# The sheaf stage of a four-layer graph network: its small network in row and column groups, and what surrounds it

## The edit

The network's first layer takes four groups of 32 rows, with the ends turned four tiles at a time (2 transposes for 8); its second layer writes four column groups, and its result goes through ScalarE (with the bias) and two transposes back. The squares go from VectorE to ScalarE. All indices are made at once, the ring holds four batches, and the gather loop is unrolled. The one-hot of the sums compares 16-bit values in pairs. `front` loads the first layer's weights four times, and the second bias into a column.

```diff
-                load(m.mlp1[:, 0:64], w1.rearrange("h k -> k h"))
...
+                for j in range(0, P, 2 * D):
+                    load(m.mlp1[j:j + 2 * D, 0:64], w1.rearrange("h k -> k h"))
+                    load(m.mlp1[j:j + D, 64:P], w1[:, D:2 * D].rearrange("h k -> k h"))
+                    load(m.mlp1[j + D:j + 2 * D, 64:P], w1[:, 0:D].rearrange("h k -> k h"))
...
-                    load(m.mlp_b2[:, k * D:(k + 1) * D], a["L3_gnn_b2"][None, :].to_broadcast([P, D]))
+                for k in range(8):
+                    load(m.mlp_b2[k * D:(k + 1) * D, :], a["L3_gnn_b2"][:, None])
...
-            gather(nc, m, pool, m.node20, idx, ring, idx_s, gathered, TB, total // 2)
+            pool.wait_ge(idx_s, 1)
+            for n in range(total):
+                if n >= DEEP:
+                    pool.wait_ge(ends_s, n - DEEP + 1)
+                for j in range(TB):
+                    t = n * TB + j
+                    pool.indirect_dma_start(ring[:, n % DEEP, j, :], None, m.node20,
+                                            bass.IndirectOffsetOnAxis(ap=idx[:, t:t + 1], axis=0)).then_inc(gathered[n % DEEP], 16)
...
             def spread_hots(n, h):
                 wait(dve, used, n - 1)
-                nc.vector.tensor_tensor(hot[:, h], slot_field(m, n * TB, TB, LO)[:, :, None].to_broadcast([P, TB, P]),
-                                        m.iota_row[:, None, :].to_broadcast([P, TB, P]), ALU.is_equal).then_inc(hot_s, 1)
+                shape = [P, TB // 2, P, 2]
+                low16 = lo16[:, bass.ds(n * TB, TB)].rearrange("q (a t) -> q a t", t=2)
+                nc.vector.tensor_tensor(hot[:, h], low16[:, :, None, :].to_broadcast(shape), iota2[:, None, :, :].to_broadcast(shape),
+                                        ALU.is_equal).then_inc(hot_s, 1)
...
-                if inside(n + 2, total):
-                    indices(n + 2, h)
...
-                dve.wait_ge(v_s, 2 * n + 2)
-                link(nc.vector.tensor_tensor(flat(vec), v_ps[:, :, :], m.mlp_b2[:, None, :].to_broadcast([P, TB, 2 * D]), ALU.add))
-                link(nc.vector.tensor_tensor(sq[:, :, :, :], vec[:, :, :, :], vec[:, :, :, :], ALU.mult))
-                nc.vector.tensor_reduce(norm[:, :, :], sq[:, :, :, :], AX.X, ALU.add).then_inc(norm_s, 1)
+                dve.wait_ge(square_s, n + 1)
+                nc.vector.tensor_reduce(norm[:, :, :], square[:, :, :, :], AX.X, ALU.add).then_inc(norm_s, 1)
...
+                act.wait_ge(vt_s, n + 1)
+                nc.scalar.activation(vec_t[:, :], vt_ps, ACT.Identity, bias=m.mlp_b2[:, 0:1]).then_inc(vec_t_s, 1)
+                act.wait_ge(v_s, n + 1)
+                nc.scalar.activation(square[:, :, :, :].rearrange("q t a d -> q t (a d)"), v_ps[:, :, :], ACT.Square).then_inc(square_s, 1)
...
-                for c in range(0, TB * P, 512):
-                    nc.tensor.matmul(hid_ps[:, c:c + 512], m.mlp1[:, :], ends_t[:, c:c + 512], start=True, stop=True).then_inc(hp_s, 1)
...
+                for q in range(4):
+                    rows = slice(32 * q, 32 * q + 32)
+                    last = nc.tensor.matmul(hid_ps[:, q, 0:2 * P], m.mlp1[rows, :], ends_t[rows, :], start=True, stop=True)
...
+            def vectors(n):
+                for q in range(4):
+                    if q % 2 == 0:
+                        pe.wait_ge(hid_s, 2 * n + q // 2 + 1)
+                    last = nc.tensor.matmul(vt_ps[32 * q:32 * q + 32, :], m.mlp2[:, :], hid[:, q, :], start=True, stop=True,
                                             skip_group_check=True)
+                last.then_inc(vt_s, 1)
+
+            def turned_back(n):
+                pe.wait_ge(vec_t_s, n + 1)
+                wait(pe, unit_s, n)
+                for g in range(2):
+                    last = nc.tensor.transpose(v_ps[:, 4 * g:4 * g + 4, :].rearrange("q t c -> q (t c)"), vec_t[:, g * P:(g + 1) * P],
+                                               m.ident[:, :])
                 last.then_inc(v_s, 1)
```

More of the change, by code:

```diff
@@ L179, in _ @@
                 w1, w2 = a["L3_gnn_W1"], a["L3_gnn_W2"]
-                load(m.mlp1[:, 0:64], w1.rearrange("h k -> k h"))
-                load(m.mlp1[0:D, 64:P], w1[:, D:2 * D].rearrange("h k -> k h"))
-                load(m.mlp1[D:2 * D, 64:P], w1[:, 0:D].rearrange("h k -> k h"))
+                for j in range(0, P, 2 * D):
+                    load(m.mlp1[j:j + 2 * D, 0:64], w1.rearrange("h k -> k h"))
+                    load(m.mlp1[j:j + D, 64:P], w1[:, D:2 * D].rearrange("h k -> k h"))
+                    load(m.mlp1[j + D:j + 2 * D, 64:P], w1[:, 0:D].rearrange("h k -> k h"))
                 for k in range(2):
@@ L1285, in one_hot @@
                                    m.iota_row[:, None, :].to_broadcast([P, HB, P]), ALU.is_equal)
[L1288 to L1298, removed]
 def attention_rows(nc, m):
@@ L1894, in sheaf_messages @@
 def sheaf_messages(nc, m):
-    total = NT // TB
+    total, DEEP = NT // TB, 4
     with ExitStack() as ctx:
         sb, ps, sem = makers(nc, ctx, "sh")
-        idx, ring, low = sb("idx", [P, 2, TB], I32), sb("ring", [P, 2, TB, HW]), sb("low", [P, 2, TB * P], FP16)
-        hot, hot_t = sb("hot", [P, 2, TB, P], BF16), sb("hot_t", [P, TB * P], BF16)
-        ends, ends_t, hid = sb("ends", [P, 2, TB, 2, D]), sb("ends_t", [2 * D, TB * P]), sb("hid", [P, TB * P])
+        idx, ring, low = sb("idx", [P, NT], I32), sb("ring", [P, DEEP, TB, HW]), sb("low", [P, 2, TB * P], FP16)
+        hot, hot_t = sb("hot", [P, 2, TB // 2, P, 2], BF16), sb("hot_t", [P, TB * P], BF16)
+        lo16, iota2 = sb("lo16", [P, NT], BF16), sb("iota2", [P, P, 2], BF16)
+        ends, ends_t = sb("ends", [P, 2, TB, 2, D]), sb("ends_t", [P, 2 * P])
+        hid, vec_t = sb("hid", [P, 4, 2 * P]), sb("vec_t", [P, 2 * P])
+        square = sb("square", [P, TB, 2, D])
         vec, sq, swap = sb("vec", [P, TB, 2, D]), sb("sq", [P, TB, 2, D]), sb("swap", [P, TB, 2, D])
@@ L1904, in sheaf_messages @@
         rest, three, both = sb("rest", [P, TB, D]), sb("three", [P, 2, TB, 3 * D], BF16), sb("both", [P, 2, TB, 2, D])
-        xd, et_ps, hid_ps = ps("xd", [P, TB, HW]), ps("et_ps", [2 * D, TB * P]), ps("hid_ps", [P, TB * P])
+        xd, turned, hid_ps = ps("xd", [P, TB, HW]), ps("turned", [P, 2, 2 * P]), ps("hid_ps", [P, 4, 512])
+        et_ps, vt_ps = turned[:, 0, :], turned[:, 1, :]
         v_ps, sums = ps("v_ps", [P, TB, 2 * D]), ps("sums", [P, 512])
-        gathered, loaded = [[sem("gathered0")], [sem("gathered1")]], [sem("loaded0"), sem("loaded1")]
+        gathered, loaded = [sem(f"gathered{k}") for k in range(DEEP)], [sem("loaded0"), sem("loaded1")]
         names = ("idx_s", "hot_t_s", "hot_s", "xd_s", "ends_s", "et_s", "ends_t_s", "hp_s", "hid_s", "v_s", "vec_s", "norm_s",
-                 "root_s", "three_s", "kept_s", "used", "chain")
+                 "root_s", "three_s", "kept_s", "used", "chain", "low_s", "vt_s", "vec_t_s", "unit_s", "square_s")
         (idx_s, hot_t_s, hot_s, xd_s, ends_s, et_s, ends_t_s, hp_s, hid_s, v_s, vec_s, norm_s, root_s, three_s,
-         kept_s, used, chain) = map(sem, names)
+         kept_s, used, chain, low_s, vt_s, vec_t_s, unit_s, square_s) = map(sem, names)
         block = ctx.enter_context(nc.Block())
-        LINKS = 17
+        LINKS = 14
         shape = [P, TB, 2, D]
@@ L1932, in _, with far_hots @@
         def _(dve):
[L1933 to L1938, removed]
+            def far_hots(q, j):
+                n, h = 4 * q + j, j % 2
+                dve.wait_ge(loaded[h], (2 * q + j // 2 + 1) * 16)
                 wait(dve, xd_s, n)
@@ L1943, in spread_hots, with gather_ends @@
                 wait(dve, used, n - 1)
-                nc.vector.tensor_tensor(hot[:, h], slot_field(m, n * TB, TB, LO)[:, :, None].to_broadcast([P, TB, P]),
-                                        m.iota_row[:, None, :].to_broadcast([P, TB, P]), ALU.is_equal).then_inc(hot_s, 1)
-            def gather_ends(q, h):
-                n = 2 * q + h
-                dve.wait_ge(gathered[h][0], (q + 1) * 16 * TB)
+                shape = [P, TB // 2, P, 2]
+                low16 = lo16[:, bass.ds(n * TB, TB)].rearrange("q (a t) -> q a t", t=2)
+                nc.vector.tensor_tensor(hot[:, h], low16[:, :, None, :].to_broadcast(shape), iota2[:, None, :, :].to_broadcast(shape),
+                                        ALU.is_equal).then_inc(hot_s, 1)
+            def gather_ends(q, k):
+                n, h = 4 * q + k, k % 2
+                dve.wait_ge(gathered[k], (q + 1) * 16 * TB)
                 dve.wait_ge(xd_s, n + 1)
-                nc.vector.tensor_copy(ends[:, h, :, 0, :], ring[:, h, :, 0:D])
-                nc.vector.tensor_copy(coef[:, h, :], ring[:, h, :, D])
+                nc.vector.tensor_copy(ends[:, h, :, 0, :], ring[:, k, :, 0:D])
+                nc.vector.tensor_copy(coef[:, h, :], ring[:, k, :, D])
                 nc.vector.tensor_copy(ends[:, h, :, 1, :], xd[:, :, 0:D]).then_inc(ends_s, 1)
@@ L1956, in gather_ends, with turn @@
```

(71 more changed lines are left out.)

## The program it belongs to

```python
def reflection(a, b):
    h = jax.nn.relu(jnp.concatenate([a, b], axis=1) @ W1.T + b1)      # 32 -> 64
    return h @ W2.T + b2                                              # 64 -> 16

def householder(v):
    vn = v / jnp.maximum(jnp.linalg.norm(v, axis=1, keepdims=True), 1e-12)
    return jnp.eye(d)[None] - 2.0 * vn[:, :, None] * vn[:, None, :]
xs, xd = x[src], x[dst]
F_s, F_d = householder(reflection(xs, xd)), householder(reflection(xd, xs))
L_sd = -jnp.einsum('eki,ekj->eij', F_s, F_d)
coef = deg_inv_sqrt[src] * deg_inv_sqrt[dst]
msg_s = coef[:, None] * jnp.einsum('eij,ej->ei', L_sd, xd)
msg_d = coef[:, None] * jnp.einsum('eji,ej->ei', L_sd, xs)
out = x - jnp.zeros_like(x).at[src].add(msg_s) - jnp.zeros_like(x).at[dst].add(msg_d)
return jax.nn.relu(out)
```

## Where the time went without the edit

| what | value |
|---|---|
| median of 3 runs | 7855.04 us (7853.08 to 7856.96) |
| the profiled execution | 7873.43 us, span 7871.5 us |
| first and last gather issue of the sheaf stage | 6148.65 us; the last few near 7268 us |
| 6200 to 7200 us, inside the stage: busy TensorE, VectorE, GpSimd, ScalarE | 952.15, 884.33, 764.99, 265.71 us |
| granted TensorE clock in that stretch | 0.50 of full speed |
| last source rows copied in by VectorE (batch 103) | 7272.16 us |
| VectorE one-hot of 16-bit values in pairs, 128x1024, in another stage (adj_hot) | 685 ns each |
| weight loads in `front`: last issue; TensorE counting ends; VectorE still at work | 88.05 us; about 109 us; to 120 us |

### One profiled run, no edit

The page is one execution under the profiler, slowest core; times in us unless marked ns, Lnnn a source line. Parts: engine busy times, 40 slices in busy tenths (PEclk is TensorE's granted clock), DMA queues, the critical chain, the costliest instruction groups (busy, mean ns, idle before and its releaser), DMA issues. The chain is left out here.

```text
span 7871.5 us, 120571 instructions
## 1 busy us (share of the span) xinstructions
PE 5694.0 (72%) x33629; PEld 3861.3 (49%) x33630; DVE 5882.8 (75%) x11473; ACT 1618.2 (21%) x2693; POOL 4350.0 (55%) x4159
## 2 busy tenths in 40 slices
PE   5444444644446888886999994655497799999999
PEld 4333334544444555554555552344243566666555
DVE  8666663933336999998999998999200688888998
ACT  1111110100003555552222221342000122222000
POOL 3777777777775777773777774000000577777000
PEclk7555555555557999998999997899798555555999
DMA  4222223311123333342111110221546212222000
GB/s 137 61 65 63 64 64 95 94 38 37 37 42 54 84 83 83 84 80 43 44 44 43 44 44 19 82 107 51 218 176 242 36 32 32 32 32 29 0 0 1
DMA packets 488002, 514.23 MB, mean 65 GB/s; under 512 B 250028, under 2 KB 393268, under 8 KB 477819
## 3 DMA queue, kind: packets, MB, share of 16 engines
q1 hardware_dynamic: 344410, 446.64, 18.6%
q0 software_dynamic: 132160, 43.32, 6.3%
q10 hardware_dynamic: 11232, 21.73, 0.9%
HBM read 415.02 MB, written 96.22 MB: 65 GB/s over the span
## 5 line engine op out<-in xcount | busy, mean ns | idle before, releaser
L1297 POOL DMA_INDIRECT sh_ring<-node,sh_idx x832 | 856.5, 1029 | 1488.9 <-DVE sh_idx L1934 1230.1
L1546 POOL DMA_INDIRECT slots<-sm_rec,sm_row x832 | 899.0, 1081 | 385.3 <-issue 208.9
L1373 POOL DMA_INDIRECT mx_ring<-node,mx_idx x832 | 862.4, 1037 | 320.1 <-issue 223.2
L948 POOL DMA_INDIRECT mid_ring<-typed,mid_idx x832 | 874.6, 1051 | 259.7 <-issue 253.3
L570 POOL DMA_INDIRECT slots<-rank_staged,rank_row_i x800 | 829.7, 1037 | 284.4 <-issue 261.7
L520 PE MATMUL rank_found<-rank_next_sb,rank_hot_hi_t 25*125 25x128 f32 x1600 | 374.3, 422 | 616.4 <-ACT rank_next_sb L498 612.7
L1656 PE MATMUL sm_sums<-sm_both,sm_hot 128*128 128x512 f32 x1664 | 787.7, 596 | 0.4 <-DVE sm_both L1577 0.2
L1153 PE MATMUL mid_sums<-mid_ring,mid_hot_d 128*128 128x17 f32 x1664 | 391.7, 375 | 453.4 <-DMA mid_ring<-typed,mid_idx 441.1
L520 PEld LDWEIGHTS rank_found<-rank_next_sb,rank_hot_hi_t 25*125 25x125 f32 x1600 | 347.4, 324 | 642.1 <-issue 635.1
L1153 PEld LDWEIGHTS mid_sums<-mid_ring,mid_hot_d 128*128 128x128 f32 x1664 | 383.4, 312 | 469.9 <-issue 469.9
L2174 PE MATMUL srl_sums<-srl_outer,srl_hot_lo 128*128 128x400 f32 x1664 | 560.8, 500 | 7.4 <-DVE srl_outer L2156 7.4
(11 more groups left out here) (422 smaller groups left out, 12663.0 us busy)
## 6 DMA issues: line engine op xcount, KB each, us to landing
strips<-near SPq DMA_DIRECT2D x76, 1600.0 KB, 12.3
mx_far<-far_row SPq DMA_DIRECT2D x208, 256.0 KB
rank_key_row<-key_rows SPq DMA_DIRECT2D x100, 488.3 KB
near<-adj_whole SPq DMA_DIRECT2D x175, 256.0 KB, 2.0
sm_low<-low_row SPq DMA_DIRECT2D x208, 128.0 KB
sh_low<-low_row SPq DMA_DIRECT2D x104, 256.0 KB
feat_t<-mid_out ACTq DMA_DIRECT2D x104, 204.0 KB
mx_feat<-feat_t SPq DMA_DIRECT2D x208, 102.0 KB
```

The costliest lines, as they stand in the source:

```text
L948: pool.indirect_dma_start(ring[:, n % DEEP, j, 0:D], None, m.typed, bass.IndirectOffsetOnAxis(ap=idx[:, t:t + 1], axis=0)).then_inc(gather ...
L1297: pool.indirect_dma_start(ring[:, h, j, :], None, table, bass.IndirectOffsetOnAxis(ap=idx[:, h, j:j + 1], axis=0)).then_inc(part, 16)
L1373: pool.indirect_dma_start(ring[:, n % DEEP, j, :], None, m.node40, bass.IndirectOffsetOnAxis(ap=idx[:, t:t + 1], axis=0)).then_inc(gathere ...
L1546: pool.indirect_dma_start(m.slots2, bass.IndirectOffsetOnAxis(ap=row2[:, t:t + 1], axis=0), rec2[:, t, :], None).then_inc(ordered, 16)
```

## Timing with the edit

Faster: a run takes 0.61% less time than it did.

The kernel after took 7806.89 us (median; 7805.9 to 7809.91), the kernel before 7855.09 us: a ratio of 0.9939, with a 95% interval of 0.9924 to 0.9953. That is 48.2 us less, and faster by more than 0.2%.

A forecast was written before the change was run, and what follows sets the result against it. The prediction took GpSimd's gathers to bound the sheaf stage, about 1121 us. At most 5 us of waits and about 5 us of tail, against gather noise of several us, gave 7849 us, range 7828 to 7880 us.

The forecast's parts named there:

- 1 back for a longer copy: At the start of the sheaf stage, the larger index copy costs about 1 us.
- GpSimd sets the pace: In the sheaf stage, GpSimd's 832 gathers, gaps and waits take about 1121 us, 10.8 us for each batch of eight.
- A freer VectorE should not quicken the gathers: Sheaf gathers keep their time; two other stages pay 1037 and 1051 ns each, one with VectorE mostly idle.
- The ring and the indices give back 5.5 us at most: In the sheaf stage, a deeper ring and indices made at once save at most GpSimd's 5.5 us waiting for indices.
- The tail gives 3 to 8 us: Behind the last gather, two turns of VectorE, near 28 us before, shorten by 3 to 8 us.
- The one-hot near 685 ns, the bias and squares gone, 1.6 us a batch off VectorE: VectorE's sheaf work, with an index copy of 0.17 us, falls some 1.6 us a batch, 163 us over 104 batches.
- TensorE would lose a like share: In the sheaf stage, TensorE's 952 us of work per 1000 falls by a share like VectorE's.
- The expected waiting for gathers: In the sheaf stage, nearly all the time taken off VectorE and TensorE turns into waiting for gathers.
- The weight loads stay hidden: Fifteen added weight loads take 9 us and end near 100 us, inside the first stage, which lasts to 120 us.
- TensorE's turn might grow to 11.2 us: Rival: TensorE's sheaf turn exceeds the gathers' 10.8 us, costing 42 us more, 7897 us; chance of over 0.2% slower 0.18.

## Review

### Why the prediction was wrong

The measured gain is 48 us where 6 were forecast (its own terms, 5.5 us of waits, 5 of tail and 1 back for a longer copy, come to 9.5), and it takes two parts of the change at once. Its main cause is a pair: VectorE's one-hot of 1230 ns held GpSimd's gathers, and behind them TensorE's old network filled its engine, 5 us from being the limit itself. The proof: with the old one-hot alone put back into the kernel after, the stage returned to 1146.5 us (1146.6 before, 1097.9 after); with the old network alone put back, it stood at 1142.0 us.

- **GpSimd sets the pace.** Right for the kernel before, by a margin of 5 us. The prediction called three engines nearly full, but did not work out what the next limit was: TensorE, busy 957 us and waiting 43 us of every 1000 as soon as either the one-hot or the gather alone was improved, in a stage of 1141 to 1142 us. The trace of before had it already: 952.2 us of work and 47.8 us of waiting for the copy of TensorE's own output.
- **A freer VectorE should not quicken the gathers.** This step failed. It took 1029 ns as the price of a gather, because two other stages pay 1037 and 1051 ns, one of them with VectorE mostly idle (47% busy). In the kernel after, this stage's gathers averaged 991 ns, 32 us less over 832 of them. The median gather was 947 ns in this stage and in both of the others; the mean lay above it because of holds. In the sheaf stage all 50 gathers of 1.3 us or more ended 0.81 to 0.83 us behind a one-hot that ran when they opened. The busy share of VectorE says nothing of that. With the old one-hot cut into four pieces, 17% more VectorE time a batch (1.44 against 1.23 us), the gathers averaged 984 ns; in one piece, 1048 ns. The two other stages were no measure of an undisturbed gather, as the trace of before shows: in the one with VectorE 47% busy, 103 of the 104 one-hots of 1219 ns held a gather, which ended 0.81 to 0.82 us behind them (40 us in all), and one gather of 25.3 us alone adds 29 ns to the mean; in the other, 202 gathers of over 1.0 us opened under VectorE's scans of 1271 ns. No run changed those stages.
- **The ring and the indices give back 5.5 us at most.** Mis-sized, and on the wrong term. The 5.5 us were 18 waits of 0.3 us, no longer than an ordinary gap. The gaps that nothing explains were taken as fixed at 258.8 us, but seven of them, of 1.8 to 2.0 us, belonged to the looped gather, and with the unrolled one gaps and index waits together fell by 11.1 us. With the looped gather put back in the kernel after, the seven gaps returned and the stage was 9.1 us longer, by one trace of each.
- **The tail gives 3 to 8 us.** Right: 25.7 to 20.1 us, 5.6 us less.
- **The one-hot near 685 ns, the bias and squares gone, 1.6 us a batch off VectorE.** Right: 693 ns, and 884.3 us of work for 92.6 batches became 767.5 us for 96.5. That TensorE would lose a like share was far too low (952 to 558 us of 1000). The expected waiting for gathers also came: 169.2 us of VectorE's 1000 in after against 9.2 before.
- **The weight loads stay hidden.** Right so far as the trace shows it: the first stage's successor issued its first scatter at 138.4 us before and 138.0 us after.
- **TensorE's turn might grow to 11.2 us.** It did not. The groups of rows and columns made the first layer 1.24 us a batch (118.7 us in 96) where it had been 3.78 us (347.5 in 92), and the second 1.19 us (115.4 in 97) where it had been 3.60 us (334.9 in 93); in the second, weights and moving data also changed places, so that the column groups' own share is not shown. By the Trainium skill's page "TensorEngine Tiling (Array Packing)", section "Key Properties", separate tiles of the array can run in parallel; the trace agrees for the row groups: 768 matmuls of 709 ns each cover only 118.7 us. TensorE then waited 359 us of 1000 for VectorE's ends.

### What to carry to other kernels

Where an engine paces a stage, read the spread of its instructions, not their mean: a median of 947 ns under a mean of 1029 ns says that something stretches a few, and adding start and length in the timeline shows which instruction of which engine they end behind. Cut or shorten the single long VectorE instruction that meets GpSimd's gathers; here its length counted, not VectorE's share. In the kernel after two instructions of 0.42 us are next: each held 93 gathers, to 1110 and 1067 ns on average, some 27 us more than at 944 ns. And where several engines are over 90% busy, work out the second limit before pricing the first: the shorter one-hot alone and the new gather alone were worth nothing here, and the one-hot with the new network took 40 us off the stage.

### What the runs showed of the hardware

- In the sheaf stage of the eight traces, an indirect gather on GpSimd that opened while VectorE ran an instruction on two SBUF operands, over 0.06 us after its start and over 0.2 us before its end, was held every time (1339 gathers, over 1.02 us each), and ended 0.81 to 0.85 us behind that instruction. Undisturbed, a gather takes 0.94 to 0.95 us. The longest were 2.02 us under a 1.23 us one-hot, and 1.47 us under one of 0.69 us. Order counts: no gather that opened within the first 0.03 us of a one-hot was held.
- Of other VectorE instructions met in that way, a tensor-scalar comparison of 16-bit values (128x1024, 0.48 us) held 209 gathers of 211; sums along a row (tensor-reduce) and tensor-tensor instructions that read PSUM held none of 260.
- Four pieces issued back to back let the gather in between: it then ended 0.81 to 0.85 us behind the piece that it met, and no gather under them took more than 1.23 us.
- A loop of 16 gathers on GpSimd shows a gap of nearly 2 us every seventh pass, 146 to 152 us apart (longest wait 2.0 us in before, 2.1 us with the loop restored); in the kernel after, the unrolled form has no gap over 0.3 us. What the loop does there was not settled.
- The gains of the parts did not add up: new one-hot alone 0.9995 (0.9985 to 1.0004), new gather alone 1.0000 (0.9990 to 1.0009), both together 0.9994 (0.9985 to 1.0004), and with the new network 0.9939 (0.9924 to 0.9953). The new network alone was not run; with the new gather and the old one-hot it gave 0.9992 (0.9982 to 1.0001).
